# VectorE's bias passes of a batch's first pair: the third score stage moved in front of the ranks' operations

### What does this kernel compute?

```
# block 1: causal attention, 16 heads of 64, per batch of 512 rows
q, k, v = LN(x) @ Wq, LN(x) @ Wk, LN(x) @ Wv
scores  = q k^T / 8 + slope[h] * (i - j);  masked where j > i
out     = softmax(scores) v;   attn = out @ Wo + bo
x1 = x + LN(attn)
# block 2: a linear layer; block 3: linear attention over 1024-scaled states (x2, x3)
# block 4: mixture of 64 experts, top 8
gates = softmax(LN(x3) @ wg^T);  top 8 of 64 per row
rank of a row within its expert (count of earlier rows that chose it), valid if below 160
rows go to their expert's slot, expert (w1, silu, w2), and are summed back with their gates
```

### What was edited?

VectorE's stage-2 passes of a batch's first pair are taken out of L2 at the head of step 1 and are put into slot B of step 0: inside the loop between `gates2` and `slots`, at the first boundary directly into slot B. L2 in step 1 stays only for the very first batch. For the other pairs L2 is as it was. No other engine's list is altered, and neither are the passes, their operands or their waits.

```diff
             def extras(g, at_slot, p, following):
+                if g == 0 and p is None and at_slot == "B":
+                    bias_round(following, 0, 2)
                 if p is not None:
                     for part in VECTOR_AT.get((g, at_slot), ()):
+                        if part == "slots":
+                            bias_round(following, 0, 2)
                         post(p, part)
...
                     elif part[0] == "L":
-                        bias_round(*prev, 2)
+                        if g != 1 or a[0] is None and a[1] == 0:
+                            bias_round(*prev, 2)
```

### Where does the old version spend its time?

One profiled execution on the slowest core, in us unless ns is written; L12 is line 12 of the kernel. 1 busy time (PEld: TensorE's weight loads), 2 busy tenths in 40 slices (PEclk: granted clock), 3 DMA queues, 4 the chain that ended last, 5 costly groups with the idle time before them and its releaser, 6 DMA issues.

```text
span 2097.4 us, 37509 instructions
## 1 busy us (share of the span) xinstructions
PE 2058.9 (98%) x11780; PEld 1539.2 (73%) x11780; DVE 946.0 (45%) x3719; ACT 823.7 (39%) x2122; POOL 840.8 (40%) x958
## 2 busy tenths in 40 slices
PE   9999999999999999999999999999999999999998
PEld 5555666566656656666667666899999999999956
DVE  3536556565574574566546523222222222222236
ACT  5746646645556475466564112111111111111110
POOL 3436527437356276275274604122222223222332
PEclk9999999999999999999999999999999999999999
DMA  6800002100100000000003201477888788778841
GB/s 206 254 1 11 11 22 77 45 15 22 36 20 13 32 16 4 33 20 19 12 17 129 98 11 44 158 259 264 269 267 265 263 270 266 260 263 260 279 113 60
DMA packets 101731, 245.69 MB, mean 117 GB/s; under 512 B 22412, under 2 KB 78187, under 8 KB 93240
## 3 DMA queue, kind: packets, MB, share of 16 engines
q1 hardware_dynamic: 75448, 224.09, 29.6%
q0 software_dynamic: 26112, 19.55, 5.8%
HBM read 193.97 MB, written 87.91 MB: 134 GB/s over the span
## 4 chain that ended last, share of the span: by engine, by line
PE 92%; DVE 3%; ACT 3%; issue 2%; POOL 0%; DVEq 0%; ACTq 0%; POOLq 0%
PE bank L1934 20%; PE bank L1543 10%; PE bank L1947 10%; PE bank L1589 8%; PE bank L1579 7%; PE bank L1554 7%; PE bank L1841 6%; PE bank L1565 5%; PE bank L1534 5%; PE bank L1853 4%; ACT pT L788 2%; PE bank L1626 1%; PE bank L1634 1%; PE bank L1602 1%; PE bank L1642 1%
## 5 line engine op out<-in xcount | busy, mean ns | idle before, releaser
L681 POOL TENSOR_TENSOR prob<-prob,rsum 128x512 f32<-128x512 f32 (+3 forms) x512 | 350.1, 715 | 486.5 <-DVE rsum L1091 486.3
L1934 PE MATMUL bank<-pT,big_w 128*128 128x160 f32 x3072 | 438.2, 299 | 0.0
L1934 PEld LDWEIGHTS bank<-pT,big_w 128*128 128x128 f32 x3072 | 422.7, 190 | 0.1
L804 ACT ACTIVATE prob<-prob,negmax 128x512 f32<-128x512 f32 (+3 forms) x512 | 284.5, 564 | 216.8 <-DVE negmax L1082 216.8
L687 POOL DMA_INDIRECT disp<-send,slot x288 | 283.1, 983 | 189.9 <-DVE slot L1268 102.6
L733 POOL DMA_INDIRECT acc<-qk,token_e x64 | 99.1, 1548 | 488.2 <-ACT qk L964 185.3
L1082 DVE CUSTOM_DVE_ANT_0 prob<-bank,bias 128x512 f32<-128x512 f32 (+3 forms) x512 | 220.8, 487 | 155.6 <-PE bank L1554 145.1
L957 ACT ACTIVATE pT<-bank 128x480 f32<-128x480 f32 x128 | 73.0, 570 | 458.8 <-PE bank L1934 458.8
L1543 PE MATMUL bank<-xT,big_w 128*128 128x512 f32 x512 | 245.3, 602 | 2.6 <-ACT v_s L788 1.7
L1406 DVE TENSOR_TENSOR pT<-pT,bank 128x480 f32<-128x480 f32 x128 | 83.8, 654 | 335.9 <-PE bank L1934 335.8
L1947 PE MATMUL bank<-pT,big_w 128*128 128x160 f32 x1536 | 219.3, 300 | 0.0
(11 more groups left out here) (195 smaller groups left out, 2378.9 us busy)
## 6 DMA issues: line engine op xcount, KB each, us to landing
big_w<-ew SPq DMA_DIRECT2D x64, 1536.0 KB, 7.0
big_w<-ew SPq DMA_DIRECT2D x64, 768.0 KB, 5.5
disp<-send SPq DMA_DIRECT2D x1, 10272.0 KB, 39.6
xT<-disp SPq DMA_DIRECT2D x64, 160.5 KB, 5.3
disp<-send,slot POOLq DMA_INDIRECT x288
x<-x SPq DMA_DIRECT2D x8, 512.0 KB, 3.9
x_d<-x SPq DMA_DIRECT2D x8, 512.0 KB, 2.7
hT_d<-hT SPq DMA_DIRECT2D x8, 512.0 KB, 2.6
```

The source lines that it names most:

```text
L681: i = g.tensor_tensor(pr, pr, rsum[:, n, j:T].rearrange("p (t a) -> p t a", a=1).to_broadcast([P, T - j, P]), ALU.mult)
L804: a.activation(prob_rows(n, t), prob_rows(n, t), ACT.Exp, bias=negmax[:, n, t:t + 1], scale=-1.0, accum_out=psumm[:, n, t:t + 1]).then_inc ...
L1934: i = mm(bank[2 * half + 1 - part][:, q * CAP:(q + 1) * CAP], w1[:, c, f * P:(f + 1) * P], xbT[:, c], start=(c == 0), stop=(c == C - 1), s ...
```

### How fast was the old version?

| | |
|---|---|
| time, median of 3 runs | 2101.25 us (2099.38 to 2101.3) |
| the profiled execution: its time, and its span | 2099.48 us, 2097.4 us |
| PE busy | 2058.9 us (98% of the span) |
| VectorE, ScalarE, GpSimd busy | 946.0, 823.7, 840.8 us (45%, 39%, 40%) |
| TensorE's granted clock | 1.000 of full speed |

### Did it help?

Change in run time: -0.53%.

| | before | changed |
|---|---|---|
| median of 5 runs | 2099.75 us (2099.26 to 2101.3) | 2089.67 us (2088.56 to 2089.85) |
| profiled execution's span | 2097.4 us | 2087.8 us |
| PE idle (span less busy) | 38.5 us | 29.9 us |

The ratio is 0.9947, 95% interval 0.9936 to 0.9959: 10.1 us faster. The forecast was 2090.5 us, a gain of 10.7, range 2087.5 to 2095.5.

What follows compares the result with a forecast made beforehand. PE was taken as the bound, busy 2058.9 of 2097.4 us and 92% of the chain. With 10.7 us gained and 0 paid, the median of 2101.25 would become 2090.5 us, range 2087.5 to 2095.5.

Steps and rivals of the forecast that it cites:

- What bounds the kernel: PE, busy 2058.9 of 2097.4 us; its longest wait is score matmuls for VectorE's bias passes, seven times, 8.8 us.
- What is removed: At seven boundaries S1 follows S0 directly: 8.8 us of idle plus 0.27 of overlap each, 10.7 us gained.
- What is added in front of the ranks: Two passes, 0.78 us, in VectorE's 1.00 us idle before `valid`: cost taken as 0, at most 6.4 us.
- The rival that the gap is too short: VectorE reaches `valid` late and PE's idle before the second projection half grows: 2092.1 us, without cover 2096.9; chance 0.11.
- What else moves: Exponentials, reciprocals and GpSimd's products run earlier, J0 by 1.10 us; 0.8 and 0.6 us of room at the transposes, no new wait.
- the room in front of the transposes: Time between GpSimd's products being done and PE's transposes needing them: 0.8 us at the first, 0.6 at the last.
- My price for their staying late: If J0 gained nothing, GpSimd's products would come late and PE lose 0.5 us per boundary, 3.6 in all.
- The jump: VectorE's loop jump, 2.86 us at five boundaries, hidden by 1.73 us of idle plus 0.8 at the transposes, 2.5 together.
- the slower rival: VectorE's jump grows: beyond 2.5 us PE pays, beyond 4.1 a boundary is slower; three times as long 2106.6 us; chance 0.03.

Runs made afterwards that it cites:

- the five more operations: Changed kernel with five unused maximum reductions added in front of the two passes at the six boundaries of the loop's body: 2104.61 us, ratio 1.0019.
- the version with early ranks: Changed kernel with PE's rank matmuls moved into the first projection half, passes still in front of the ranks' operations: 2087.49 us, ratio 0.9939 to the kernel before.
- The last experiment: Kernel before, VectorE's order untouched, with PE doing V4 between S0 and S1 in step 1 of each batch: 2095.56 us, ratio 0.9979.

### Why was the prediction right?

**What bounds the kernel.** Right. PE's waits named the place, and the seven waits of 8.8 us are gone.

**What is removed: 10.7 us.** Right to the tenth in the profiles: 10.70 from the seven boundaries, counted between the starts of V4. The step from the 8.8 us of idle to 10.7, the lost overlap of 0.27 per break, was needed: 3.51 to 1.92 at the second boundary is 1.59, where the idle time was 1.31. The medians' gain is 10.1 us, with an interval of 8.6 to 13.4 (from 0.9959 and 0.9936 of 2099.75), in which 10.7 lies; 0.94 of the profiled gain was lost at the kernel's start.

**What is added in front of the ranks: 0.** Right. The passes began with no gap, as the earlier trace rows had it, and even inside the last 0.09 us of the operation before. PE's wait is 5.1 us as before. The second pass starts 0.34 us after the first, which lasts 0.42. The rule of the Trainium skill (VectorE: DVE Perf Modes, "The DRAIN you can't avoid"), taken without its exception, does not agree with these rows either; by it the forecast would have been 2092.1. The rival that the gap is too short was right in kind, as the five more operations show, and it holds in the version with early ranks; here 0.32 us were left.

**What else moves.** Right: J0 follows the variances by 0.23 us and GpSimd follows J0 by 0.32 (295.00 to 295.32), as taken, and the room in front of the transposes is 0.88 to 1.24 us, forecast as 0.8. I had the reciprocals as a side effect that merely must not be late. The last experiment shows that they and the exponentials carry part of the gain. My price for their staying late, 0.5 per boundary and 3.6 us in all, is of the size of the 0.29 to 0.55 found there, but partly by luck: I had it as one wait for GpSimd, and the run has it mostly at the last transposes and in the next step.

**The jump.** Here the working was wrong, without hurting the sum. I took the 2.86 us of the earlier trace rows as the whole jump and 1.73 us of idle as its cover, 2.5 with the transposes. Behind the jump lies a second gap of 2.25 to 2.39 us, shown by the passes placed there, and it uses up that 1.73: at the third boundary of the kernel before the sum was already 0.2 us late by it. So 1.73 has to come off the 2.5 and the 4.1 that I gave as thresholds of the slower rival. It did not come true because the jump did not grow: the gap in front of the sum's first operation is 2.79 to 3.13 us at the five jumps, and was 2.79 to 3.07. That the body's number of instructions is the reason, as I argued, no run tests.

### What carries over to other kernels?

When an engine waits for a small piece of work, look for what that piece stands behind on its own engine, and move it in front of the first instruction there that waits for a third party; the break in a stream of matmuls is worth more than its idle time, by the overlap that comes back. The exact place is not what matters: both places tried ahead of the jump and the sum gave the same 10 us. What becomes late next must come forward with it, or a part of the gain, here a fifth to a third, goes there.

### What did the runs show of the hardware?

In the run with the passes behind it, the loop's jump on VectorE takes 5.1 to 5.3 us until the first pass runs, in two pieces: 2.7 to 2.9 us, then one instruction, then 2.25 to 2.39 us more. What the pieces are, no run isolates, but the DMA rows of that run point to the loading of instructions: on the queue that they mark as q14, instruction, one packet of 0.01 MB falls into each of the ten gaps, and none between 1004 and 1020 us, where the loop falls through and the gap is 0.16. The length is not fixed: with the passes behind the ranks' operations the sum's second operation starts 4.36 us after the last pass, as soon as PE's half has ended, so there the two pieces take that at most.

The Trainium skill (Advanced Engine Details and Errata, "Control Flow Timing") gives about 51 ns for a branch that is always taken and 108 ns for compare-and-branch. The loop's own instructions take 0.06 us each in the chain above, near the first figure; the gaps behind them together are some fifty times the second, and for a jump back over a loop's body as long as this one the measurement decides.

TensorE's granted clock fell in the second projection half, to 0.52 over 3 us at the second boundary, at five of six boundaries where 1.09 us of its work in 3.17 us had gone before; at the sixth, behind the same work, it stayed at 1.00, as it did behind 0.85 us of idle in the changed kernel. The fall cost about 1.7 us on a 7 us stretch, beside 2.08 us of idle ahead of it.
